# A graph network with nucleus attention: first cut, moments and start of each step rewritten

### What is the reference?

```python
h = relu(layernorm(x));  x = x + A @ (h @ W + b) / deg          # A = adj != 0
X = relu(layernorm(x));  S = adj + I                            # Rf, Rb: S over its row sums, over its column sums
Xf = Xb = Xa = X;  Z = 0
for s in range(2):
    logits = (Xa @ W1) @ W2 @ (Xa @ W3).T
    # softmax, sort, keep the smallest set of largest entries with mass >= 0.9, softmax over what is kept
    A = nucleus_softmax(logits, 0.9)
    Xf, Xb, Xa = Rf @ Xf, Rb @ Xb, A @ Xa
    Z = Z + Xf @ U1[s] + Xb @ U2[s] + Xa @ U3[s]
out = x + layernorm(X + Z) * gamma + beta
```

### Which lines change?

- Second step: GpSimd computes the interpolated first cut itself (with a power of -1 in place of VectorE's reciprocal), and the goal times the four side signs; VectorE compares the mass under the cut, times the signs, with that, and the settling operations stand beside those of the interpolation.
- Late logits of the next tile are copied at the head of `step`, ahead of the wait for the cut.
- For tile 0 of each step the Sign pass is replaced: VectorE counts the entries under the cut and ScalarE reads the count.
- Layer norms: `bn_aggr` gives mean and variance, EPS enters as the bias of the square root, and the shift is made by one operation with one tensor input per tile.
- Second layer norm: turning the next team comes ahead of projecting this one, keys and queries are taken out a team later, the reload of the queries begins a team earlier, and the logits of tile 0 start chunk by chunk as the keys come.
- Some small cells of memory are placed elsewhere.

```diff
@@ -159,8 +159,8 @@
         ones_bf = sb("ones_bf", [P, 1], BF16)
 
         stats = sb("stats", [P, NT, 6])
-        mean = sb("mean", [P, NT])
-        var = sb("var", [P, NT])
+        moments_of_tile = sb("moments_of_tile", [P, NT, 2])
+        mean, var = moments_of_tile[:, :, 0], moments_of_tile[:, :, 1]
         rstd = sb("rstd", [P, NT])
         row_n = sb("row_n", [P, NT])
         col_n = sb("col_n", [P, NT])
...
+        whole_row = [row_scalars[:, 3:4], row_scalars[:, 7:8]]
         astray = row_scalars[:, 4:5]
         ceiling = row_scalars[:, 5:6]
...
@@ -212,14 +212,17 @@
         my_total = mine[:, 4:5]
         my_target = mine[:, 5:6]
         my_slack = mine[:, 6:7]
+        goal = mine[:, 3:4]
         bracket = mine[:, 8:12]
+        goal_by_side = mine[:, 12:16]
         ends_t = sb("ends_t", [P, 4])
         ends_c = sb("ends_c", [P, 4])
         sides = sb("sides", [P, 4])
         which = sb("which", [P, 8], I32)
         reach = sb("reach", [P, 2])
-        weight = sb("weight", [P, 1])
-        goal = cells[:, 0:1]
+        weight = sb("weight", [P, 2])
+        lower_count = weight[:, 1:2]
+        weight = weight[:, 0:1]
         under = sb("under", [P, 1])
         settled = sb("settled", [P, 1], I32)
         k_sums = cells[:, 1:2]
@@ -229,6 +232,10 @@
...
@@ -243,7 +250,6 @@
         real_row = sb("real_row", [P, 1])
         top = cells[:, 7:8]
         kept = cells[:, 6:7]
-        below = sb("below", [P, 1])
         odd = sb("odd", [P, 32])
         odd_t = rest[:, 0:32]
         odd_q = sb("odd_q", [P, 1])
...
@@ -473,7 +484,7 @@
                     sp.dma_start(q_tile[b][DA * h:DA * (h + 1), :], dram_tile(q_dram[s], tile_of(m, b))).then_inc(q_in[s][b], DMA)
 
             for g, (t0, n) in enumerate(TEAMS):
-                if g == NTEAM - 1:
+                if g == NTEAM - 2:
                     for b in range(2):
                         sp.wait_ge(team_stored[b], DMA * stores_of(g + (g + b) % 2))
                     for b in range(2):
...
@@ -586,6 +597,8 @@
             G.memset(count_cap[:, :], float(PICKS[0]))
             G.memset(offsets[:, 0:1], TOP_BITS * math.log(2.0))
             G.memset(offsets[:, 1:2], -MEAN_LEAST)
+            G.memset(power[:, :], -1.0)
+            G.memset(least_var, EPS)
             for rank in range(8):
                 G.memset(ranks[:, rank:rank + 1], float(rank))
...
@@ -707,8 +720,16 @@
                     pool.drain()
                 G.tensor_tensor(span[:, :], lead[:, b, 10:12], lead[:, b, 8:10], ALU.subtract)
                 pool.drain()
-                G.tensor_copy(lead[:, b, 2:3], span[:, 1:2])
-                G.tensor_tensor(lead[:, b, 1:2], span[:, 0:1], lead[:, b, 11:12], ALU.mult).then_inc(lead_ready, 1)
+                G.tensor_tensor(span[:, 0:1], span[:, 0:1], lead[:, b, 11:12], ALU.mult)
+                G.tensor_tensor(span[:, 1:2], span[:, 1:2], power[:, :], ALU.pow)
+                pool.drain()
+                G.tensor_tensor(span[:, 0:1], span[:, 0:1], span[:, 1:2], ALU.mult)
+                pool.drain()
+                G.tensor_tensor(lead[:, b, 0:1], span[:, 0:1], lead[:, b, 8:9], ALU.add)
+                pool.drain()
+                G.tensor_scalar(lead[:, b, 3:4], lead[:, b, 0:1], AIM[1], lead[:, b, 6:7], ALU.mult, ALU.add)
+                pool.drain()
+                G.tensor_scalar(lead[:, b, 12:16], sides[:, :], lead[:, b, 3:4], None, ALU.mult).then_inc(lead_ready, 1)
             def centre_result(t, m, b):
                 pool.wait_ge(y_moments, t + 1)
...
@@ -731,8 +752,9 @@
             def deviation_x(g):
                 t0, n = TEAMS[g]
                 act.wait_ge(moments_x, g + 1)
-                A.activation(rstd[:, t0:t0 + n], var[:, t0:t0 + n], ACT.Sqrt).then_inc(deviations_x, 1)
-
+                A.activation(rstd[:, t0:t0 + n], var[:, t0:t0 + n], ACT.Sqrt, bias=least_var).then_inc(deviations_x, 1)
+
+            act.wait_ge(consts_ready, 1)
             deviation_x(0)
             for g, (t0, n) in enumerate(TEAMS):
                 if g + 1 < NTEAM:
...
@@ -812,6 +834,11 @@
                     last = A.activation(q_team[g % 2][rows, cols], flip_ps[g % 2][rows, cols], ACT.Copy)
                 last.then_inc(queries_out, 1)
 
+            def turned_x(g):
+                n = TEAMS[g][1]
+                act.wait_ge(first_turned, g + 1)
+                A.activation(turned_team[g % 2][:, 0:n * D], lg[g % 2][:, 0:n * D], ACT.Copy).then_inc(first_x, 1)
+
             deviation(0)
             for g, (t0, n) in enumerate(TEAMS):
...
@@ -820,12 +847,14 @@
                 for t in range(t0, t0 + n):
                     A.activation(xcur[:, t, :], x1_all[:, t, :], ACT.Relu, scale=rstd[:, t:t + 1], bias=mean[:, t:t + 1]).then_inc(
                         tile_ready, 1)
+                if g >= 1:
+                    turned_x(g - 1)
                 act.drain()
                 A.activation(parts[:, t0:t0 + n, 0:D], xcur[:, t0:t0 + n, :], ACT.Copy).then_inc(high_second, 1)
-                act.wait_ge(first_turned, g + 1)
-                A.activation(turned_team[g % 2][:, 0:n * D], lg[g % 2][:, 0:n * D], ACT.Copy).then_inc(first_x, 1)
-                if g > 0:
-                    queries(g - 1)
+                if g >= 2:
+                    queries(g - 2)
+            turned_x(NTEAM - 1)
+            queries(NTEAM - 2)
             queries(NTEAM - 1)
             act.wait_ge(x1_stored, DMA * NTEAM)
 
...
@@ -844,22 +873,30 @@
                     A.activation(slack[b], total[b], ACT.Copy, scale=1.0 - NUCLEUS)
                     A.activation(target[b], total[b], ACT.Copy, scale=NUCLEUS)
                     act.drain()
-                    A.activation(tried[b][0].bitcast(I32), centre[:, :], ACT.Identity, scale=FIRST_MEAN[s] * BITS,
-                                 bias=first[:, :])
+                    last = A.activation(tried[b][0].bitcast(I32), centre[:, :], ACT.Identity, scale=FIRST_MEAN[s] * BITS,
+                                        bias=first[:, :])
+                    if isinstance(t, int) and t == 0:
+                        last.then_inc(tried_ready, 1)
                     A.activation(bias[:, :], slack[b].bitcast(I32), ACT.Copy, scale=SCALAR_POWER[s],
                                  bias=SCALAR_POWER[s] * ((SCALAR_AIM[s] - (1 - s)) * BITS - 256.0 * BITS))
                     act.drain()
 
-                def refine(b, r):
-
-                    every = 2 if s == 0 and r == 0 else 1
+                def refine(b, r, halved=False):
+
+                    every = sampled(s, r)
                     seen, sample = unused[s][:, 0:-(-N // every)], expo[b][:, 0:N:every]
-                    A.activation(seen, sample, ACT.Sign, scale=-1.0, bias=tried[b][r], accum_out=signs[:, :])
+                    if not halved:
+                        A.activation(seen, sample, ACT.Sign, scale=-1.0, bias=tried[b][r], accum_out=signs[:, :])
                     if s == 0 and r == 1:
                         A.activation(goal_at[:, :], tried[b][1], ACT.Identity, scale=AIM[0] + GUARD, bias=slack[b])
                     act.drain()
                     A.activation(seen, sample, ACT.Relu, scale=-1.0, bias=tried[b][r], accum_out=lack[:, :])
-                    A.activation(neg_count[:, :], signs[:, :], ACT.Copy, scale=-0.5, bias=-(-(-N // every)) / 2.0 - GUARD / every)
+                    if halved:
+                        act.wait_ge(counted, 2 * s + r + 1)
+                        A.activation(neg_count[:, :], lower_count, ACT.Copy, scale=-1.0, bias=-GUARD / every)
+                    else:
+                        A.activation(neg_count[:, :], signs[:, :], ACT.Copy, scale=-0.5,
+                                     bias=-(-(-N // every)) / 2.0 - GUARD / every)
                     if s == 0 and r == 1:
                         A.activation(last_bias[:, :], goal_at.bitcast(I32), ACT.Copy, scale=POWER, bias=-POWER * 256.0 * BITS)
                     act.drain()
@@ -874,6 +911,8 @@
                     last = A.activation(after.bitcast(I32), tried[b][r].bitcast(I32), ACT.Identity, bias=step_by[:, :])
                     if r == 1:
                         last.then_inc(expo_ready[0], 1)
+                    elif halved:
+                        last.then_inc(tried_ready, 1)
                     act.drain()
 
                 def diffused(t, m, b):
@@ -985,7 +1024,7 @@
                 for t in range(2):
                     exponentials(t, t)
                     for r in range(EVALS_SCALAR[s]):
-                        refine(t, r)
+                        refine(t, r, halved=(t == 0))
                 diffused(0, 0, 0)
                 if s == 0:
                     skewed_loop(act, first_step)
...
@@ -1084,6 +1125,11 @@
                         last = T.transpose(lg[g % 2][:, (c * n + j) * P:(c * n + j + 1) * P], xcur[:, t0 + j, c * P:(c + 1) * P],
                                            ident[:, :])
                 last.then_inc(first_turned, 1)
+
+            turn_x(0)
```

(130 more changed lines are left out.)

### Where does the old version spend its time?

One profiled execution on the slowest core, in us unless ns is written; L12 is line 12 of the kernel. 1 busy time (PEld: TensorE's weight loads), 2 busy tenths in 40 slices (PEclk: granted clock), 3 DMA queues, 4 the chain that ended last, 5 costly groups with the idle time before them and its releaser, 6 DMA issues.

```text
span 2033.3 us, 37528 instructions
## 1 busy us (share of the span) xinstructions
PE 1781.7 (88%) x11660; PEld 1313.8 (65%) x11660; DVE 1648.6 (81%) x4042; ACT 1374.5 (68%) x2209; POOL 607.7 (30%) x950
## 2 busy tenths in 40 slices
PE   3999954699999999994976599999999999999997
PEld 2888832477777777773763366666666666666665
DVE  6444474889999999998862899999999999999996
ACT  5222256788888988883834668686767677777752
POOL 4000030355444444442441031313131313222220
PEclk9999977899999999997988799999999999999999
DMA  6899721444444444442433010101010101010122
GB/s 156 199 202 202 191 94 46 90 99 115 115 115 111 112 110 110 110 115 57 110 81 117 21 42 21 41 21 41 21 41 21 41 21 40 22 37 25 37 90 70
DMA packets 235346, 168.27 MB, mean 83 GB/s; under 512 B 188451, under 2 KB 220577, under 8 KB 235168
## 3 DMA queue, kind: packets, MB, share of 16 engines
q1 hardware_dynamic: 221264, 117.44, 21.3%
q0 software_dynamic: 3744, 22.14, 7.0%
q10 hardware_dynamic: 10288, 28.12, 4.2%
HBM read 107.99 MB, written 37.49 MB: 72 GB/s over the span
## 4 chain that ended last, share of the span: by engine, by line
DVE 44%; PE 21%; DVEq 18%; issue 10%; ACT 3%; DMA 3%; ACTq 0%; POOL 0%; POOLq 0%; SPq 0%
DVE stats L1566 5%; DVE stats L1556 5%; DVE window L1453 5%; DVEq L1755 4%; DVE probs_t L1549 4%; DVE scraps L1453 4%; PE lg L1121 3%; DVEq L1613 2%; DVE sorted_e L1575 2%; DVE window L1609 2%; DMA probs_t<-row_scalars 2%; DVEq L1573 2%; DVE expo L1436 2%; PE bank L1057 2%; PE bank L1056 2%
## 5 line engine op out<-in xcount | busy, mean ns | idle before, releaser
L1144 PE MATMUL bank<-both,s_tile 128*128 128x512 f16 x1352 | 301.6, 380 | 16.2 <-issue 16.2
L1213 PE MATMUL bank<-xcur,probs_t 128*128 128x256 f32 x1352 | 296.1, 379 | 0.0
L1121 PE MATMUL lg<-k_t,q_tile 64*128 64x512 f32 (+1 forms) x820 | 192.8, 572 | 101.0 <-DVE expo L1436 92.9
L647 POOL TENSOR_TENSOR window<-window,probs_t 128x832 f16<-128x832 f32 x104 | 255.9, 2461 | 80.8 <-ACT probs_t L898 68.4
L1213 PEld LDWEIGHTS bank<-xcur,probs_t 128*128 128x128 f32 x1352 | 254.9, 190 | 33.6
L1144 PEld LDWEIGHTS bank<-both,s_tile 128*128 128x128 bf16 x1352 | 132.6, 98 | 165.5 <-issue 18.3
L1436 DVE TENSOR_SCALAR_CACHE_REDUCE expo<-lg 128x1024 f32 (+1 forms) x208 | 205.0, 1022 | 36.7 <-PE lg L1121 17.7
L686 POOL TENSOR_TENSOR aims<-found 128x2 f32<-128x2 f32 x26 | 5.1, 195 | 619.3 <-ACT found L866 619.3
L1121 PEld LDWEIGHTS lg<-k_t,q_tile 64*128 64x128 f32 x820 | 69.9, 194 | 184.2 <-DVE expo L1436 120.5
L839 ACT ACTIVATE expo<-expo,below_max 128x3327 f32<-128x3327 f32 x52 | 159.4, 3066 | 38.2 <-DVE below_max L1444 36.5
L861 ACT ACTIVATE turned<-expo,found 128x3327 uint8<-128x3327 f32 x52 | 159.7, 3071 | 3.6
(11 more groups left out here) (302 smaller groups left out, 3729.9 us busy)
## 6 DMA issues: line engine op xcount, KB each, us to landing
s_tile<-s_scratch SPq DMA_DIRECT2D x28, 832.0 KB, 4.4
expo<-in_adj POOLq DMA_DIRECT2D x25, 831.8 KB, 9.6
s_tile<-s_scratch ACTq DMA_DIRECT2D x24, 832.0 KB, 4.7
s_scratch<-s_tile SPq DMA_DIRECT2D x14, 832.0 KB, 9.7
s_scratch<-probs_t SPq DMA_DIRECT2D x6, 832.0 KB, 9.7
s_scratch<-window SPq DMA_DIRECT2D x6, 832.0 KB, 9.5
q_tile<-q_scratch SPq DMA_DIRECT2D x104, 32.0 KB, 2.1
xa_scratch<-ht ACTq DMA_DIRECT2D x26, 128.0 KB, 2.2
```

Source lines behind the costliest of these rows:

```text
L647: last = G.tensor_tensor(natural_lo[:, cols], window[:, cols], natural_hi[:, cols], ALU.subtract)
L1121: last = T.matmul(lg[c % 2][:, h * CHUNK:h * CHUNK + w], q_tile[b][DA * h:DA * (h + 1), :], k_all[DA * h:DA * (h + 1), s, c0:c0 + w], star ...
L1144: last = T.matmul(s_ps[:, 0:width], s_tile[b][:, k, :], moving, start=(k == 0 and part == 0), stop=(k == NT - 1 and part == 1))
L1213: last = T.matmul(kept_ps[1][:, 0:D], probs_t[:, k * P:(k + 1) * P], xcur[:, k, :], start=(k == 0), stop=(k == NT - 1))
```

### What were the times without the change?

| what | value |
|---|---|
| median time | 2035.64 us |
| profiled execution: time, span | 2034.94 us, 2033.3 us |
| granted TensorE clock, mean | 0.957 of full speed |
| busy: PE, DVE, ACT, POOL | 1781.7, 1648.6, 1374.5, 607.7 us |
| chain that ended last | DVE 44%, PE 21%, DVEq 18%, issue 10%, ACT 3%, DMA 3% |
| last projection of keys ends; queries of the first tile stored and loaded again | 306.8 us; 308.4 to 313.4 us |
| first logits of the first step; VectorE's first cut there | 313.6 us; 339.8 us |
| ScalarE's start of the second step, up to GpSimd's first bracket | 1087.3 to 1106.5 us |

### Faster or slower?

Change in run time: -1.7%.

The changed kernel takes 1999.89 us (median of 4 runs, 1999.62 to 2000.34) against 2035.41 us before; the ratio is 0.9826, 95% interval 0.9809 to 0.9843. The forecast was 1998 us. The sum came out; its terms did not.

What follows compares the result with a forecast made beforehand. The prediction took VectorE to set the second step's pace, TensorE close behind. Terms 25 + 3.5 + 6 + 3.5 = 38 us saved gave 1998 us, range 1986 to 2012.

Steps and rivals of the forecast that it cites:

- The failed step: Second step, each tile: lead and goal work off VectorE plus a shorter chain save 0.95 us, 25 us over 26 tiles.
- the lead computation: Second step, VectorE's stretch from 1525.85 to 1526.40: 0.55 us per tile that goes to GpSimd.
- no wait for another engine: Second step: VectorE goes from one tile's window pass to the next, 34.30 us, without waiting for another engine.
- GpSimd works ahead: Second step: GpSimd, busy 80.40 of 300 us, works ahead and can take over VectorE's 0.55 us stretch per tile.
- The new moments and shifts: Layer norms: as many small operations as before, so a gain of zero.
- 3.5 + 6 us forecast: Start of first step: counts replacing tile 0's Sign passes save 3.5 us; earlier logits and tile 1's earlier copy about 6.
- no longer wait for the last queries' round trip: Start of first step: tile 0's logits are freed of this wait; with tile 1's earlier copy about 6 us together.
- The start of the second step, 3.5 us forecast: Two Sign passes go, 6.1 us, less some 2.5 us for GpSimd's longer chain and slower counts: 3.5 us.
- nothing there: First step, per tile: VectorE keeps its work, so no gain.
- The repair branch: Altered rounding of the cuts sends more tiles into repair, about 25 us each; three more give some 2073 us; slower 0.02.

### Why the total was right and its terms were not

The forecast was 1998 us; the kernel took 1999.89 us, against 2035.41 us before. The direction was right, and so was the view that VectorE sets the pace of the second step: with the longer chain put back alone the time rose to 2013.48 us and the tile from 33.84 to 34.37 us. The main cause of the outcome is the two starts, not the second step's tiles: of the 35.7 us, the trace is 20.1 us shorter up to the end of tile 0 of the first step, and 7.2 us at the start of the second step; 25 tiles of the second step gave 9.1 us. Of the single parts the shorter chain of small operations on VectorE is the largest: undone alone it cost 13.6 us of time. The counts that replace Sign passes cost 7.5 us undone alone, the order of the teams up to 7.3 us, the new shifts 2.7 us, the early logits and reload 2.4 us.

**The failed step: 0.95 us saved per tile, 25 us in all.** Measured 0.39 us per tile and 9.1 us. The forecast added 0.67 us for the lead computation and the goal taken off VectorE to about 0.48 us from the chain. The chain, the small operations between the pass that evaluates the cut and the pass that writes the window, gave 0.50 us (6.24 to 5.74 us). The head, from the reciprocal that ends a tile on VectorE to the evaluating pass of the next, gave nothing (5.44 to 5.55 us). In the kernel before, those small operations ran while TensorE was still making the late logits that VectorE copies next. The last of these logits are done 4.03 us after that reciprocal in the kernel before and 4.02 us in the changed one. With the small operations taken away VectorE waits 0.26 and 0.17 us for these logits, so that their last copy ends only 0.18 us sooner after the reciprocal. And the copy of GpSimd's result with its drain now stands behind them, exposed, 0.29 us more from there to the evaluating pass. With the longer chain put back, so that only the moved computation and the new order of the head were left, the tile took 34.37 us, 0.14 us more than before. The forecast had read "no wait for another engine" as "every operation counts", but an operation that stands ahead of a result arriving just in time fills a wait that the trace doesn't show.

**"GpSimd works ahead" held by 2.1 us, not by a tile.** It was argued from 80.40 of 300 us busy. GpSimd's bracket is needed in the very tile in which it is made. In the kernel before it was done 2.1 us ahead of VectorE's copy of it. One operation of two to four elements lasts some 3.5 us beside VectorE's 3.68 us pass with two tensor inputs, in both kernels, and the added operations make the result 2.3 us later, so that it now comes 0.1 us behind VectorE's early copies. In the changed kernel this costs nothing per tile, as VectorE turns to the late logits first. When the result of GpSimd was copied ahead of the late logits, the waits for TensorE went, but waits of 0.27 and 0.62 us for GpSimd took their place, and the tile shortened by 0.09 us only.

**The new moments and shifts, forecast as zero, gave up to 3.8 us** at the first convolution matmul (36.45 to 32.63 us). In the kernel before one shift of 128x4 elements lasted 4.25 us while GpSimd made its row of subtractions; with operations on one tensor input none is held so: four of them take 0.58 us, while GpSimd works through a row of 20 subtractions from 15.91 us on. With a two-input shift put back alone, one lasted 5.90 us, the matmul started at 34.99 us and the kernel took 2002.62 us. This was the point of "one tensor input", and the forecast counted operations in place of reading their durations. The Trainium skill, "SBUF — State Buffer", section "Who interferes with whom", says that a VectorE instruction with two SBUF inputs contends with a GpSimd instruction that reads SBUF, and one with a single input outside the two-port modes does not. The trace agrees, both ways round: VectorE's operation lasted 4.25 us, GpSimd's 3.57 us. For VectorE the experiment shows it; on GpSimd's side no run changed the operation, and there the cause is argued from the times alone.

**The start of the first step, 3.5 + 6 us forecast, gave 4.6 + 9.8 + 2.2 us.** The counts by VectorE gave somewhat more than the 3.5 us forecast: with the Sign passes back, 4.7 us more there. The copy of tile 1's logits ahead of the wait took 2.3 us from behind the first cut. The new order of the teams was not priced at all, and was the larger part of the 9.8 us: undone alone it cost 4.8 us of that stretch, while the early logits and reload, on which the forecast laid the weight, cost 2.1 us in it and 2.4 us of time. That the logits of tile 0 "no longer wait for the last queries' round trip" missed too: they no longer wait for the last queries, but still for their own reload. It starts 1.7 us earlier by its own move, and the first logits start right behind it, at 300.64 us, though the keys were done at 297.7 us. The split is uncertain by about 2 us.

**The start of the second step, 3.5 us forecast, gave 7.2 us.** The counts save 5.0 us there. GpSimd's longer bracket, 7.7 us in place of 5.8, costs about 2 us of it, as forecast. But VectorE, idle there, copies the late logits ahead of the wait, and its first pass starts 0.35 us behind the cut instead of 2.99 us. The same move that gives nothing in the steady tiles gives 2.6 us here, as VectorE waits at this point for GpSimd, not for TensorE. With GpSimd's result copied ahead of the late logits again, the first pass started 2.44 us behind the cut, so 2.1 of the 2.6 us are this order.

**The first step "nothing there": 2.3 us lost** from tile 1 to 25, most in tile 1 (27.29 in place of 25.49 us). There one of VectorE's passes with two tensor inputs lasts 3.39 us in place of 1.94 us, while GpSimd works through a row of four operations; no run isolates why.

The total came out because some 18 us too much (16 in the second step's tiles, 2.3 in the first's) met some 16 us too little (3.4 at the moments, 7.1 and 3.7 at the two starts, 1.6 in the rest). That the two sums were nearly equal is luck. Of the two causes named for the second step's tiles the chain was right, and the computation moved to GpSimd, priced higher, was wrong. The repair branch, the feared way to a slower kernel, ran as before: one tile of 56.5 us in place of 56.4.

### What carries over to other kernels?

Moving small operations off the pacing engine pays only if what comes next is already there: look at when the next input was ready, not only at whether the engine waited. An idle share says nothing on whether an engine is early; compare the end of its result with its use. Where two engines work beside each other, look for small operations that last microseconds and take a fraction of one elsewhere: one engine may be held by the other, and an operation with one tensor input in place of two may be all it takes, as it was here for VectorE's shifts.

### What did the runs show of the hardware?

- A VectorE operation of four elements per partition with two tensor inputs was held 4.25 and 5.90 us, not for one GpSimd instruction (about 0.62 us each) but through most of a back-to-back row of 8 and of 12. In the kernel before, other such operations beside GpSimd's later rows took only 0.56 and 0.64 us, and one with a single tensor input of four elements took 0.53 us in place of 0.17. So neither the length of a hold nor freedom from it follows from the number of inputs alone, and no run shows what decides it.
- The power on GpSimd, one element per partition, took 0.57 us, where its multiplications took 0.19 us. VectorE's instruction that combines a tile's statistics into mean and variance took 0.38 us for four tiles.
- The last input of the first layer norm arrived late in two of eight profiled executions (5.38 and 8.19 us of waiting), and moved the convolution by 1.6 and 4.4 us.
